# A deformable convolution and a spectral token mixer: four filters of one parity in a convolution matmul, one mixing matrix for even and odd outputs

**Profile.** How to read it: one execution, slowest core, us unless ns; L and a number is a source line. 1 busy time by engine, 2 the same in 40 slices (tenths; PEclk the granted TensorE clock), 3 DMA queues, 4 the chain that set the end, 5 groups by cost and what they waited for, 6 DMA issues and landing times.

```text
span 593.4 us, 9401 instructions
## 1 busy us (share of the span) xinstructions
PE 441.9 (74%) x3678; PEld 272.9 (46%) x3678; DVE 328.0 (55%) x800; ACT 168.0 (28%) x421; POOL 391.4 (66%) x407
## 2 busy tenths in 40 slices
PE   4989941468078909895999899408691989699997
PEld 3455430336054505453565556305350545355566
DVE  5469997793766375637563757375736563622000
ACT  1124410134034403232332235303241323233222
POOL 1068888787878787878787878787878787500000
PEclk9978965579588968899899999858697789989999
DMA  6923549913132313231323132313231323000000
GB/s 162 175 78 90 138 134 349 344 52 101 53 107 63 106 55 101 70 99 57 104 63 108 54 102 69 99 57 104 65 105 53 107 63 106 28 2 10 2 1 9
DMA packets 43764, 54.03 MB, mean 91 GB/s; under 512 B 24664, under 2 KB 34142, under 8 KB 43721
## 3 DMA queue, kind: packets, MB, share of 16 engines
q0 software_dynamic: 13824, 37.77, 21.6%
q1 hardware_dynamic: 23841, 13.42, 8.4%
q10 hardware_dynamic: 6056, 2.26, 1.6%
HBM read 50.12 MB, written 3.30 MB: 90 GB/s over the span
## 4 chain that ended last, share of the span: by engine, by line
POOL 64%; PE 16%; issue 15%; DVE 2%; DMA 1%; SPq 1%; ACT 0%; POOLq 0%
POOL G L271 47%; POOL rest L277 17%; PE bank L897 9%; PE bank L909 2%; PE bank L740 2%; PE bank L768 1%; DMA filt<-in_L_ffn_phi_dram 1%; PE bank L749 1%; DMA G<-corner_table,idx 0%; DVE G L461 0%; PE bank L832 0%; PE bank L734 0%; PE bank L928 0%; DVE G L462 0%; PE bank L853 0%
## 5 line engine op out<-in xcount | busy, mean ns | idle before, releaser
L271 POOL DMA_INDIRECT G<-corner_table,idx x288 | 282.0, 979 | 116.6 <-issue 82.9
L897 PE MATMUL bank<-filt,u_hi 128*64 128x512 f16 x1280 | 207.5, 397 | 24.5 <-DVE u_lo L496 24.5
L461 DVE TENSOR_TENSOR G<-G,bank 128x2304 f32<-128x2304 f32 x32 | 81.6, 2551 | 155.2 <-DMA G<-corner_table,idx 155.1
L668 ACT ACTIVATE u_conv<-bank,f_scale 128x256 f32<-128x256 f32 x256 | 106.0, 472 | 178.9 <-PE bank L897 177.6
L897 PE MATMUL bank<-filt,u_lo 128*64 128x512 f16 x640 | 132.3, 394 | 0.0
L897 PEld LDWEIGHTS bank<-filt,u_hi 128*64 128x64 f16 x1280 | 78.8, 112 | 86.7 <-DVE u_lo L496 19.4
L277 POOL MEMSET rest<- 128x1024 f32 x112 | 106.9, 955 | 5.5
L909 PE MATMUL bank<-u_conv,mixw 128*64 128x256 f32 (+1 forms) x640 | 74.6, 350 | 0.0
L853 PE MATMUL bank<-ident_swap,u_tok 128*128 128x128 f32 x32 | 9.8, 398 | 84.1 <-DVE u_lo L496 84.1
L897 PEld LDWEIGHTS bank<-filt,u_lo 128*64 128x64 f16 x640 | 41.2, 113 | 33.5 <-issue 5.4
L909 PEld LDWEIGHTS bank<-u_conv,mixw 128*64 128x64 f32 x640 | 44.8, 140 | 15.3 <-issue 2.8
(11 more groups left out here) (159 smaller groups left out, 389.2 us busy)
## 6 DMA issues: line engine op xcount, KB each, us to landing
filt<-filter_rows SPq DMA_DIRECT2D x16, 514.0 KB, 10.4
G<-corner_table,idx POOLq DMA_INDIRECT x288, 2.7
corner_table<-n_uT SPq DMA_DIRECT2D x12, 128.0 KB, 2.3
mixw<-in_x_dram SPq DMA_DIRECT2D x2, 512.0 KB, 5.9
filt<-in_L_ffn_M_phi_plus_dram SPq DMA_DIRECT2D x8, 128.0 KB, 4.5
out_dram<-o_sb ACTq DMA_DIRECT2D x8, 128.0 KB
filt<-n_L_ffn_M_phi_minus_dram ACTq DMA_DIRECT2D x4, 128.0 KB, 3.7
corner_table<-n_uT ACTq DMA_DIRECT2D x4, 128.0 KB, 2.9
```

The source lines that it names most:

```text
L271: pool.indirect_dma_start(G[:, k, tap, :], None, corners[bp], bass.IndirectOffsetOnAxis(ap=idx[:, q % 2, k, tap:tap + 1], axis=0)).then_in ...
L461: link(dve.tensor_tensor(g, g, w, ALU.mult))
L668: act.activation(u_conv[:, g % 2, k, b2], conv_ps[b2][:, 2 * P * k:2 * P * k + 2 * P].rearrange("c (p a) -> c p a", p=2), ACT.Copy, scale= ...
L897: last = pe.matmul(conv_ps[b2][C * src:C * src + C, :].rearrange("c (k p a) -> c k p a", k=2, p=2), u[:, NJ * bp + j2, b2, src], h, start= ...
```

**Timings so far.**

| | before |
|---|---|
| time, median of 3 runs | 595.72 us (595.21 to 596.93) |
| the profiled execution: time, span | 595.19 us, 593.4 us |
| busy: TensorE, VectorE, ScalarE, GpSimd | 441.9, 328.0, 168.0, 391.4 us |
| chain that ended last: GpSimd, TensorE, issue | 64%, 16%, 15% |
| ScalarE's copies of the products (L668), 256 of 128x256 | 106.0 us busy, mean 472 ns |
| gathers (L271), 288 | 282.0 us busy, mean 979 ns |

**Reference program.**

```python
x = x + _L0_conv_ref(_ln_c(x), ...)        # offsets, masks, gather of 4 corners x 9 taps, BN, SiLU
t = _to_tokens(x)
t = t + _L0_ffn_ref(_ln_t(t), ...)         # 4 branches on T, T/2, T/4, T/8 tokens

U_plus  = conv(phi, u)                     # K = 16 filters
U_minus = conv(phi, u * sgn) * sgn         # sgn = +1, -1, +1, ...
s = sigma ** 0.25
out = einsum('btkd,k,kde->bte', U_plus, s, Mpp) + einsum('btkd,k,kde->bte', U_minus, s, Mpm)
out = out + sum over i of (u shifted by i tokens) @ Mu[i]
# the branches are summed with weights from a hard softmax of log_weights + gumbel
```

**Modification.** Before, a convolution matmul had one source parity's 64 channels as weights and streamed two filters, for both output parities; the two source parities went to the two halves of the output. After it, a matmul has the tokens of both source parities side by side as weights (128 columns) and streams four filters of one filter parity. The odd tokens shifted by one, which the odd filter parity needs, are made by two DMAs a unit. ScalarE copies 64 x 512 pieces instead of 128 x 256. The products then have the same layout for even and odd outputs, so one mixing matrix of sums and differences serves both; the filters' scales are multiplied into it once, and no longer at each copy. Further: four warm-up matmuls instead of nine, the filters' rows and the first weighing earlier in VectorE's order, one reciprocal root for three inputs, and the pause's buffer lies in another tile.

```diff
-WARM_UP = 9
+WARM_UP = 4
+GROUP = 4
+N_GROUPS = K // GROUP
+STEPS = 4 * N_GROUPS
...
-        u_hi = sb("u_hi", [P, NQ, 2, 2, C], F16)
-        u_lo = sb("u_lo", [P, NQ, 2, 2, C], F16)
-        rest = sb("rest", [P, REST])
+        u16 = sb("u16", [P, NQ, 2, 2, 3, C], F16)
...
+            sp.wait_ge(shift_zeroed, BP)
+            for q in range(NQ):
+                sp.wait_ge(u_ready, 2 * q + 2)
+                sp.dma_start(u16[0:P - 1, q, :, :, 2], u16[1:P, q, :, :, 0]).then_inc(u_shifted, 16)
+                if q % NJ:
+                    sp.dma_start(u16[P - 1:P, q, :, :, 2], u16[0:1, q - 1, :, :, 0]).then_inc(u_shifted, 16)
...
+            def scale_mixing(s):
+                m = mixw[:, s].rearrange("c (k e) -> c k e", k=K)
+                dve.tensor_tensor(m, m, f_scale[:].unsqueeze(2).broadcast_to([P, K, C]), ALU.mult).then_inc(mix_scaled, 1)
...
             positions(0, slice(1, BLK, 2))
+            filter_rows()
             masks(0)
             weights(0)
+            weigh(0, 0, 0)
+            normalise_pixels(1, (0, 1))
+            weigh(0, 0, 1)
             positions(1)
             weights(1)
-            normalise_pixels(1, (0, 1))
-            weigh(0, 0, 0)
+            inverse_roots()
             main_weights()
-            weigh(0, 0, 1)
-            filter_rows()
...
-            def copy_products(n, g):
-
-                for b2 in range(2):
-                    act.wait_ge(conv_done[b2], K // 2 * n + g + 1)
-                    for k in range(2):
-                        act.activation(u_conv[:, g % 2, k, b2], conv_ps[b2][:, 2 * P * k:2 * P * k + 2 * P].rearrange("c (p a) -> c p a", p=2),
-                                       ACT.Copy, scale=f_scale[:, 2 * g + k:2 * g + k + 1]).then_inc(conv_copied[b2], 1)
+            def copy_products(n, i):
+
+                g, b2, par = i // 4, i // 2 % 2, i % 2
+                if i % 4 == 0 and N_GROUPS * n + g >= 2:
+                    act.wait_ge(group_mixed, N_GROUPS * n + g - 1)
+                act.wait_ge(conv_done[par], STEPS // 2 * n + i // 2 + 1)
+                for p in range(2):
+                    rows = slice(C * (1 - p), C * (2 - p))
+                    act.copy(u_conv[C * par:C * par + C, g % 2, :, b2, p, :],
+                             conv_ps[par][rows].rearrange("c (k a) -> c k a", k=GROUP)).then_inc(conv_copied[par], 1)
...
-                def convolve(g):
+                def convolve(i):
+
+                    g, b2, par = i // 4, i // 2 % 2, i % 2
...
+                    pe.wait_ge(conv_copied[par], START + STEPS * n + 2 * (i // 2))
+                    for j2 in range(j + 1):
+                        if j2 == j and i == 0:
+                            pe.wait_ge(u_ready, 2 * n + 2)
+                        if j2 == j and i == 1:
+                            pe.wait_ge(u_shifted, 16 * (7 * bp + 2 * j + 1))
+                        lag = P * (j - j2)
+                        for e, (hl, part) in enumerate(((0, 0), (0, 1), (1, 0))):
+                            last = pe.matmul(conv_ps[par][:].rearrange("c (k a) -> c k a", k=GROUP),
+                                             u16[:, NJ * bp + j2, hl, b2, par:par + 2].rearrange("s w c -> s (w c)"),
+                                             filt_h[:, GROUP * g:GROUP * g + GROUP, par, part, lag + 2:lag + 2 + P],
+                                             start=(j2 == 0 and e == 0), stop=(j2 == j and e == 2))
+                    last.then_inc(conv_done[par], 1)
...
                 def mix(k):
 
-                    for b2 in range(2):
-                        pe.wait_ge(conv_copied[b2], START + K * n + k + 1)
-                    pe.sem_inc(pe_marks, 1)
+                    g, i = divmod(k, GROUP)
...
+                    if i == 0:
+                        for par in range(2):
+                            pe.wait_ge(conv_copied[par], START + STEPS * n + 4 * (g + 1))
+                        pe.sem_inc(pe_marks, 1)
                     for s, a0, a1 in ranges:
                         for p in range(2):
                             last = pe.matmul(acc[C * p:C * p + C, 0:2 * P].rearrange("e (b a) -> e b a", b=2)[:, :, a0:a1],
-                                             mixw[:, s, p, C * k:C * k + C], u_conv[:, k // 2 % 2, k % 2, :, p, a0:a1],
+                                             mixw[:, s, C * k:C * k + C], u_conv[:, g % 2, i, :, p, a0:a1],
                                              start=False, stop=False, skip_group_check=True)
...
                 for k in range(K):
-                    if k % 2 == 0:
-                        convolve(k // 2)
+                    convolve(k)
...
-                    if k >= 2:
-                        mix(k - 2)
+                    if k >= GROUP:
+                        mix(k - GROUP)
...
-                mix(K - 2)
-                mix(K - 1).then_inc(pass_mixed, 1)
+                for k in range(K - GROUP, K):
+                    mix(k)
```

More of the change, by code:

```diff
@@ L69, in metaformer_kernel @@
         ident, swap = ident_swap[:, 0, :], ident_swap[:, 1, :]
-        fold = ident_swap[:, 2, 0:C]
+        fold, signs = ident_swap[:, 2, 0:C], ident_swap[:, 2, :]
         grid = sb("grid", [P, 8, NOFF])
@@ L104, in metaformer_kernel @@
         u_tok = sb("u_tok", [P, 2 * C])
-        u_hi = sb("u_hi", [P, NQ, 2, 2, C], F16)
-        u_lo = sb("u_lo", [P, NQ, 2, 2, C], F16)
-        rest = sb("rest", [P, REST])
+        u16 = sb("u16", [P, NQ, 2, 2, 3, C], F16)
         f_max = sb("f_max", [K, 4])
         f_diag = sb("f_diag", [K, K])
-        sig = sb("sig", [P, 4, K])
+        sig = sb("sig", [P, 3, K])
+        roots = sb("roots", [P, 3, C + K])
         f_scale = sb("f_scale", [P, K])
         br = sb("br", [P, 10, BRANCHES])
-        mu_raw = sb("mu_raw", [C, BRANCHES, 3 * C])
         mu = sb("mu", [P, 4, 3, C])
-        u_conv = sb("u_conv", [P, 2, 2, 2, 2, P])
-        w_diag = u_conv[:].rearrange("s g k b p a -> s (g k b p a)")[:, 0:BRANCHES * 3 * P].rearrange("s (r v d) -> s r v d", r=BRANCHES, v=3)
+        u_conv = sb("u_conv", [P, 2, GROUP, 2, 2, P])
+        u_conv_flat = u_conv[:].rearrange("s g k b p a -> s (g k b p a)")
+        w_diag = u_conv_flat[:, 0:BRANCHES * P].rearrange("s (r d) -> s r d", r=BRANCHES)
+        mu_raw = u_conv_flat[0:C, BRANCHES * P:BRANCHES * (P + 3 * C)].rearrange("d (r e) -> d r e", r=BRANCHES)
         o_sb = sb("o_sb", [P, 2, 2 * P])
@@ L122, in metaformer_kernel @@
         filt_h = filt[:].bitcast(F16).rearrange("s (k p h c) -> s k p h c", k=K, p=2, h=2)
-        mixw = sb("mixw", [P, 4, 2, K * C])
-        mixw_flat = mixw[:].rearrange("c s p k -> c (s p k)")
+        mixw_flat = sb("mixw", [P, 2 * BP * T + 3 * TAPS * C])
+        mixw = mixw_flat[:, 0:4 * K * C].rearrange("c (s k) -> c s k", s=4)
         late = 8 * 2 * HLEN
-        m_raw = filt[:, late:late + 4096].rearrange("d (r m k e) -> d r m (k e)", r=BRANCHES, m=2, k=8)
+        m_raw = filt[:, late:late + 4096].rearrange("d (r k e) -> d r (k e)", r=BRANCHES, k=K)
         n_pad_flat = filt[:, late + 4096:late + 4096 + BP * PH * PW]
@@ L135, in metaformer_kernel @@
         w_off_dup = mixw_flat[0:NOFF, 4096:5248].rearrange("o (t h c) -> o t h c", t=TAPS, h=2)
+        rest = mixw_flat[:, 2 * BP * T:2 * BP * T + REST]
         w_off_raw = mixw_flat[0:NOFF, 5248:5824]
@@ L157, in metaformer_kernel @@
             sem(n) for n in ("s_ident", "s_const", "s_woff", "s_w", "s_bn", "s_phi", "s_mats", "s_small"))
-        ones_ready = sem("ones_ready")
+        ones_ready, roots_set = sem("ones_ready"), sem("roots_set")
         zeroed, border_stored = sem("zeroed"), sem("border_stored")
@@ L182, in metaformer_kernel @@
         conv_copied = [sem(f"conv_copied{i}") for i in range(2)]
-        pass_mixed, mixed_copied, pass_turned = sem("pass_mixed"), sem("mixed_copied"), sem("pass_turned")
+        shift_zeroed, u_shifted, mix_scaled = sem("shift_zeroed"), sem("u_shifted"), sem("mix_scaled")
+        group_mixed, mixed_copied, pass_turned = sem("group_mixed"), sem("mixed_copied"), sem("pass_turned")
         out_copied, out_stored = sem("out_copied"), [sem(f"out_stored{i}") for i in range(2)]
@@ L187, in metaformer_kernel @@
         pool_marks, pe_marks, dve_marks, act_marks = (sem(f"{n}_marks") for n in ("pool", "pe", "dve", "act"))
-        N_SMALL = 3
-        N_MATS = 5 * BRANCHES
+        N_SMALL = 2
+        N_MATS = 3 * BRANCHES
         block = ctx.enter_context(nc.Block())
@@ L194, in load_matrices @@
             for r in branches:
-                for kh in range(2):
-                    engine.dma_start(m_raw[C * kh:C * kh + C, r, i, :].rearrange("d (k e) -> d k e", k=8),
-                                     ap(m, (r * K + 8 * kh) * C * C, [[C, C], [C * C, 8], [1, C]])).then_inc(s_mats, 16)
+                engine.dma_start(m_raw[C * i:C * i + C, r, :].rearrange("d (k e) -> d k e", k=K),
+                                 ap(m, r * K * C * C, [[C, C], [C * C, K], [1, C]])).then_inc(s_mats, 16)
```

(115 more changed lines are left out.)

3 lines of the change are left out of this document (removed).

**Forecast.** The prediction took GpSimd's chain of 288 gathers, its start and TensorE's work after the last gather to bound the kernel: 595.7 - 4.2 + 2.9 + 2.0 - 1.0 = 595.4, stated as 595.0 us, range 590.0 to 600.0.

**Outcome.** The kernel now needs 1.1% more time.

The changed kernel takes 602.0 us (median of 9 runs, 600.6 to 604.3), the kernel before 595.5 us (10 runs): a ratio of 1.011, with a 95% interval of 1.0092 to 1.0128. It is slower by 6.5 us, outside the range that was given.

A forecast was written before the change was run, and what follows sets the result against it.

The forecast's parts named there:

- The path: Whole kernel: time is the first gather's start, a fixed stretch of gathering, and TensorE's remaining work after the last gather.
- The earlier start: Prologue: four warm-up matmuls take 3.4 us instead of nine's 7.57, so the first gather, at 32.78 us, comes 4.2 us earlier.
- The forecast way to a slower end: Prologue: less warm-up lets the clock fall during the offsets' convolution, the start gains nothing, about 599.5 us; slower given 0.27.
- The longer order behind the last gather: Pass 6, after the tokens are turned: five half steps and nine mixings left instead of four and seven, 2.9 us more.
- The wait for the copies at the end of a pass: Ends of passes 6 and 7: four mixings wait for the last step's copies, about 1 us each, 2 us together.
- The step that failed first: Convolution, last two passes: streamed columns stay the same, and undivided columns give 1 us back.
- The second step that failed: GpSimd's 288 gathers: they follow each other at 1.25 us with fixed pauses, hardly waiting, so their stretch stays unchanged.
- The odd sources' shift should be covered: Convolution: the first convolution steps should hide the shift of the odd sources; no time was added for it.

**Why the prediction was wrong.**

TensorE works in eight passes, and the last gather comes in pass 6, the last but one. A half step is a group of convolution matmuls for four filters of one parity and one image; a mixing is four matmuls that add one filter's products to the sum.

The main cause of the slower kernel is TensorE's work behind the last gather. From the start of the last gather to the end it takes 95.8 us in the changed kernel and 87.3 us before, 8.5 us more, and it stays at 95.5 us when the shift and its waits are left out altogether. Read from the chain of that kernel, its 8.2 us more are 2.9 us of longer order, 1.5 us of waits for ScalarE's last copies, about 3.5 us lost where 128-column convolution and 64-column mixing take turns, and 0.4 us at a lower clock. Taking work out of this stretch took time off the kernel: the next tokens turned one step later in each pass brought the tail to 92.8 us and the kernel from 601.9 to 598.6 us, and mixing two filters at a time besides brought 91.7 and 596.3 us. (Both of these kernels have the copy for the shift cut in two, which alone left the time at 601.9 us.)

Point by point:

- **The path** (a start, a fixed stretch of gathers, then TensorE's rest behind the last gather) was right. The three parts add up in every run.
- **The earlier start** was right in mechanism and too large in size: forecast 4.2 us, measured 2.8, because the four warm-ups took 4.29 us and not 3.4 and began 0.4 us later. In an execution of the changed kernel without the shift, with the same prologue, they took 3.08 us and the gathers began 4.2 us earlier, so part of the miss is the spread of one execution. Nine warm-ups made four in the kernel before, alone, moved the first gather by 3.1 us and the time from 595.0 to 592.1 us. The forecast way to a slower end, a clock that falls in the offsets' convolution, did not happen: the second turning took 3.46 us after and 3.52 us before, and the offsets 5.0 us in both.
- **The longer order behind the last gather** was right: one half step and two mixings more, forecast as 2.9 us. Undoing one half step and one of the mixings, 2.6 us of work, took 3.0 us from the tail; the rest is a shorter stretch at the lower clock less a new wait for the shifted tokens.
- **The wait for the copies at the end of a pass** was right in mechanism: forecast 1 us in each of the last two passes, 0.74 us measured in each.
- **The step that failed first**: "With undivided columns I give it 1 us back over the last two passes". It counted streamed columns alone and expected a gain from wider matmuls. The columns did stay the same, and the wider matmuls were no faster: two half steps took 5.43 us where the same work took 5.27. But before, convolution and mixing were both 64 columns wide, and now the convolution is 128 wide with a 64-column mixing behind every half step, so TensorE changes the width twice in each. There and back costs about 0.23 us: a mixing standing alone takes 0.58 us instead of 0.43, and two half steps with their mixings 6.59 us instead of 6.13. With the mixings in pairs they took 6.34 us, and in the kernel before a mixing took 0.43 us behind a convolution and 0.58 behind a 128-column matmul, which shows that the change of width is what is paid. In the kernel without the shift, where the tail can be laid beside that of before, pass 7 was 3.2 us longer, of which the copies' wait is 0.7 and this 2.5; the rest of pass 6 was 5.0 us longer, of which 2.9 is the order, 0.7 the copies' wait, about 0.4 a longer stretch at the lower clock (0.50), and 1.0 is left for this. In place of 1 us back there were about 3.5 us more. The Trainium skill, TensorEngine Tiling (Array Packing), Key Properties, says that changing the tiling mode drains TensorE; the trace fits this, with weight loads for the mixing ahead of which TensorE's queues stood idle for 57.3 us in 112 places, where the kernel before had 2.8 us in 14.
- **The second step that failed**: the stretch of gathers was taken as fixed, and it grew by 3.3 us. With the shift left out it was 473.96 us against 476.64 with it and 473.34 before, and with the copy cut in two 473.86 to 475.16 us in three kernels: the slow copy holds gathers up on its way (one gather took 1.78 us instead of 0.95 while the copy moved 14 GB/s beside it). The size of this is known only from one execution of each kernel, and the one with 476.64 us took 2.6 us more than its kernel's median, so the median execution may lose less here.
- **"The odd sources' shift should be covered"** was wrong in the trace and nearly right for the time. The copy landed 6.6 us after VectorE had the tokens, where the kernel before stored twice the bytes in 2.3 us, and TensorE waited 36.0 us for it over the kernel. But with the waits cut to 9.1 us the kernel still took 601.9 us: in pass 6 TensorE would otherwise have stood idle until VectorE had the next tokens (that wait is 50.3 us in all with the slow copy, 87.7 us without any), and then have started at the lower clock: with the faster copy the first half step behind the tokens took 3.84 us, in the changed kernel 1.95. In the changed kernel's own tail the shift stands with TensorE's coming 1.6 us late to the tokens in pass 6 and a wait of 1.18 us in pass 7.

Put together for the spans: 2.8 us earlier, 3.3 us lost on the way, 8.5 us more at the end, 9.0 us in sum; the prediction had 4.2 us, nothing, and 3.9 us.

**What to carry to other kernels.**

Where a paced engine feeds the rest, cut the span at its first and its last piece of work, and price a change in the last part by what stands in order behind the result, not by busy time or by waits: a wait of 36 us in all was worth 1 us here, since most of it came back as idle time ahead of the gathers' result and as a lower clock behind it, and one step of order was worth 3 us. Matmuls that stream equally many columns are not equal work when they alternate with matmuls of another tile width; count the changes between the two kinds (about 0.23 us there and back here), and put several of the smaller kind together. And a gain that lies in another part of the change (here the shorter warm-up, 2.9 us) should be timed alone, since the sum hides it.

**What the runs showed of the hardware.**

A copy within SBUF of 127 rows, 65 KB in 508 pieces of 128 bytes, ran at 14 GB/s. Windows of the changed kernel while it ran (us, busy by engine, granted clock, DMA share, GB/s):

```profile
542.50:543.50 1.00, 1.00 (x6) 0.40 (x5) 0.00 (x0) 0.00 (x0) 0.00 (x0) 1.00 0.09 14
543.50:544.50 1.00, 1.00 (x6) 0.48 (x5) 0.00 (x0) 0.08 (x1) 0.00 (x0) 1.00 0.09 14
```

One engine busy throughout would make a share of 0.06, two 0.13. Cut into 112 and 15 rows, the same pieces had moved after some 3 us, and the waits fell from 36.0 to 9.1 us:

```profile
541.30:542.30 1.00, 1.00 (x6) 0.50 (x6) 0.00 (x0) 0.28 (x1) 0.00 (x0) 1.00 0.27 40
542.30:543.30 1.00, 1.00 (x6) 0.48 (x5) 0.00 (x0) 0.00 (x0) 0.00 (x0) 1.00 0.14 25
543.30:544.30 1.00, 1.00 (x7) 0.42 (x5) 0.00 (x0) 0.00 (x1) 0.00 (x0) 1.00 0.06 8
```

The Trainium skill, DMA: Bandwidth & Descriptors, Why a DMA increments its semaphore by 16 and not by 1, states that the number of engines is the largest number up to 16 that divides the slowest dimension of both sides, and names 127 partitions as a case of one engine. The faster cut copy fits this; the share of 0.09 lies above that of one engine, and how many ran, no run here shows.

Behind a long idle stretch TensorE had the lower of its two clock levels. In the changed kernel it stood idle for 4.25 us for the copy in pass 6, and then had a granted clock of 0.50 (1.2 GHz), where the kernel before had 1.00 at that place. The window of the changed kernel (us, TensorE busy, granted clock, DMA share, GB/s):

```profile
491.40:494.00 2.60, 2.51 (x12) 0.50 0.39 110
```

The length of the idle stretch alone does not tell the level: in the prologue the second turning of the pixels, 1.1 us behind an idle stretch of 0.68 us, ran at 0.54 in the changed kernel (3.46 us); in the kernel without the shift, behind 0.69 us, it ran at 1.00 (1.89 us).
